# A state-space layer with a feed-forward layer: weight preparation cut into slices of other sizes, and two groups of instructions emitted at other places

## The edit

The split of the scan's result is emitted directly behind each of the two scans, and not behind both. The 56 items of preparation are cut at 0.32, 0.64 and 0.82 of the list, and not into four equal slices. In the loop after the stages, the addition on VectorE and the activation on ScalarE are emitted behind the six matmuls, and not ahead of them.

```diff
@@ emit_scan, and emit_split is gone
                 sc.step("vector", (lambda o, sp: (lambda e: e.tensor_copy(out=o, in_=sp)))(
                     carry[:, ncc:ncc + 1], Ht[ncc][:, SS - 1:SS]),
                     reads=[("Ht", ncc)], writes=[("carry", ncc)])
-
-            def emit_split(st, ncc):
-                pre = st < NS1 // 2
-                s2 = st % (NS1 // 2)
                 if not pre:
                     hi = H_hiF[ncc][:, s2 * SS:(s2 + 1) * SS]
                     lo = H_loF[ncc][:, s2 * SS:(s2 + 1) * SS]
...
             NSL = NS1
-            prep_slices = [prep_items[(len(prep_items) * i) // NSL:
-                                      (len(prep_items) * (i + 1)) // NSL]
+            _cw = [0.0, 0.32, 0.64, 0.82, 1.0]
+            prep_slices = [prep_items[int(len(prep_items) * _cw[i]):
+                                      int(len(prep_items) * _cw[i + 1])]
                            for i in range(NSL)]
...
                 emit_scan(st, 0)
                 emit_mmbu(st, 1)
                 emit_scan(st, 1)
-                emit_split(st, 0)
-                emit_split(st, 1)
                 emit_prep(prep_slices[st], pbufs)
...
                 for tt in range(NST):
                     for dc in range(DC):
                         bk = 2 + dc % 2
-                        uh = u_hiF[:, dc * TL + tt * ST: dc * TL + (tt + 1) * ST]
-                        ul = u_loF[:, dc * TL + tt * ST: dc * TL + (tt + 1) * ST]
-                        sc.step("vector", (lambda o, a, b2: (lambda e: e.tensor_tensor(
-                            out=o, in0=a, in1=b2, op=OP.add)))(usum[dc % 2][:, :], uh, ul),
-                            reads=[("uhit", tt), ("ulot", tt)], writes=[("usum", dc % 2)])
-                        sc.step("scalar", (lambda o, s, scl: (lambda e: e.activation(
-                            out=o, in_=s, func=AF.Identity, bias=0.0, scale=scl)))(
-                            t2b[dc % 2][:, :], usum[dc % 2][:, :], dp1_sb[:, dc:dc + 1]),
-                            reads=[("usum", dc % 2), "dp1"], writes=[("t2b", dc % 2)])
                         k = 0
...
                                 k += 1
+                        uh = u_hiF[:, dc * TL + tt * ST: dc * TL + (tt + 1) * ST]
+                        ul = u_loF[:, dc * TL + tt * ST: dc * TL + (tt + 1) * ST]
+                        sc.step("vector", (lambda o, a, b2: (lambda e: e.tensor_tensor(
+                            out=o, in0=a, in1=b2, op=OP.add)))(usum[dc % 2][:, :], uh, ul),
+                            reads=[("uhit", tt), ("ulot", tt)], writes=[("usum", dc % 2)])
+                        sc.step("scalar", (lambda o, s, scl: (lambda e: e.activation(
+                            out=o, in_=s, func=AF.Identity, bias=0.0, scale=scl)))(
+                            t2b[dc % 2][:, :], usum[dc % 2][:, :], dp1_sb[:, dc:dc + 1]),
+                            reads=[("usum", dc % 2), "dp1"], writes=[("t2b", dc % 2)])
```

## The program it belongs to

```python
# u: (4, 4096, 1024), N = 256, HIDDEN = 3072, SCALE = 1/127
lam = sigmoid(einsum('btd,nd->btn', u, Wl) + bl)
Bu = einsum('btd,nd->btn', u, Wb)
def step(h, inp):
    lam_t, bu_t = inp
    h = lam_t * h + bu_t
    return (h, h)
_, H = scan(step, h0, (lam, Bu))              # over time
y = einsum('btn,dn->btd', H, Wc) + u * Dp
x = layernorm(u + y)
gate = einsum('bsd,hd->bsh', x, w_gate * SCALE)   # int32 weights
up = einsum('bsd,hd->bsh', x, w_up * SCALE)
out = layernorm(x + einsum('bsh,dh->bsd', silu(gate) * up, w_down * SCALE))
```

## The kernel as it stood

| quantity | value |
|---|---|
| time, median of 2 runs | 1975.85 us (1884.73 and 2066.98) |
| the profiled execution's own time | 1881.87 us |
| its span on the slowest core (6) | 1880.3 us |
| spans of the 8 cores | 1866.9 to 1880.3 us |
| TensorE matmul busy | 1444.2 us (77%) |
| VectorE busy | 388.1 us (21%) |
| ScalarE busy | 408.3 us (22%) |
| the four stages and their preparation | 36.8 to 505.5 us |
| the loop after them begins | 506.5 us |

### Profiler output for the unedited kernel

The page is one execution under the profiler, slowest core; times in us unless marked ns, Lnnn a source line. Parts: engine busy times, 40 slices in busy tenths (PEclk is TensorE's granted clock), DMA queues, the critical chain, the costliest instruction groups (busy, mean ns, idle before and its releaser), DMA issues.

```text
span 1880.3 us, 19489 instructions; the slowest of 8 cores (1866.9 to 1880.3 us)
## 1 busy us (share of the span) xinstructions
PE 1444.2 (77%) x7216; PEld 715.4 (38%) x7216; DVE 388.1 (21%) x592; ACT 408.3 (22%) x539; POOL 91.0 (5%) x177
## 2 busy tenths in 40 slices
PE   3763938556463333999997999997999997999993
PEld 2442524333222323444443444443444443444441
DVE  2340210301153232122103122103211104111103
ACT  2342331422233444111101211101111002111001
POOL 0001010000000000000010000011000010000010
PEclk9885968768596565999998999997999997999996
DMA  4448273462500000222221322221322222222121
GB/s 108 144 129 163 68 153 71 85 139 42 132 1 1 0 1 0 96 76 77 75 71 56 103 78 78 74 73 59 98 76 76 73 73 84 78 75 79 51 73 51
DMA packets 85164, 142.84 MB, mean 76 GB/s; under 512 B 33360, under 2 KB 34384, under 8 KB 85072
## 3 DMA queue, kind: packets, MB, share of 16 engines
q1 hardware_dynamic: 35152, 70.27, 12.5%
q0 software_dynamic: 18048, 52.44, 12.3%
q10 hardware_dynamic: 31872, 18.88, 3.3%
HBM read 133.17 MB, written 27.26 MB: 85 GB/s over the span
## 4 chain that ended last, share of the span: by engine, by line
PE 65%; DMA 12%; DVE 9%; ACT 6%; issue 5%; DVEq 0%; ACTq 0%; POOL 0%; POOLq 0%; SPq 0%
PE pp L676 36%; PE pp L714 14%; DMA wbufd<-wdT_s 4%; PE ppA L448 2%; DMA cvgu<-wg 2%; PE ppB L470 2%; PE ppB L448 2%; PE ppA L470 2%; DMA cvgu<-wu 2%; DVE stat L232 2%; ACT x1tok L253 1%; ACT stgw L306 1%; DVE res L727 1%; ACT t2b L555 1%; PE pbf L279 1%
## 5 line engine op out<-in xcount | busy, mean ns | idle before, releaser
L676 PE MATMUL pp<-x1hi,wbufg 128*128 128x512 bf16 x768 | 296.3, 386 | 5.2 <-DMA wbufg<-wgT_s 5.2
L714 PE MATMUL pp<-hh_hi,wbufd 128*128 128x512 bf16 x768 | 290.9, 379 | 7.5 <-DMA wbufd<-wdT_s 5.7
L676 PE MATMUL pp<-x1lo,wbufg 128*128 128x512 bf16 x768 | 295.7, 385 | 0.0
L676 PE MATMUL pp<-x1lo,wbufu 128*128 128x512 bf16 x768 | 291.2, 379 | 0.0
L676 PE MATMUL pp<-x1hi,wbufu 128*128 128x512 bf16 x768 | 291.1, 379 | 0.0
L714 PE MATMUL pp<-hh_lo,wbufd 128*128 128x512 bf16 x768 | 291.0, 379 | 0.0
L686 DVE TENSOR_TENSOR hhf<-g_sb,pp 128x512 f32<-128x512 f32 x96 | 66.0, 687 | 460.0 <-PE pp L676 460.0
L692 ACT ACTIVATE hh_hi<-hhf 128x512 bf16<-128x512 f32 x96 | 60.4, 630 | 345.7 <-DVE hhf L686 345.7
L279 PE MATMUL pbf<-idbf,cvgu 128*128 128x128 bf16 x384 | 48.1, 307 | 112.5 <-DMA cvgu<-wg 55.8
L714 PEld LDWEIGHTS pp<-hh_hi,wbufd 128*128 128x128 bf16 x768 | 74.8, 97 | 120.9 <-issue 39.5
L676 PEld LDWEIGHTS pp<-x1hi,wbufg 128*128 128x128 bf16 x768 | 76.3, 99 | 98.9 <-issue 11.2
(11 more groups left out here) (103 smaller groups left out, 1411.2 us busy)
## 6 DMA issues: line engine op xcount, KB each, us to landing
wbufg<-wgT_s SPq DMA_DIRECT2D x96, 256.0 KB, 2.7
wbufu<-wuT_s SPq DMA_DIRECT2D x96, 256.0 KB, 2.7
wbufd<-wdT_s POOLq DMA_DIRECT2D x96, 256.0 KB, 2.9
utok<-u_pre SPq DMA_DIRECT2D x16, 512.0 KB, 5.2
utok<-u_main SPq DMA_DIRECT2D x16, 512.0 KB, 4.5
out<-x1tok POOLq DMA_DIRECT2D x16, 512.0 KB, 2.9
cvwd<-wd POOLq DMA_DIRECT2D x8, 768.0 KB, 10.7
cvgu<-wg POOLq DMA_DIRECT2D x24, 256.0 KB, 6.6
```

Of the source, the lines that this page charges most:

```text
L676: lambda e: e.matmul(o, l, r, start=st_, stop=sp_)))(
L714: lambda e: e.matmul(o, l, r, start=st_, stop=sp_)))(
```

## On the chip

The kernel needs nearly the same time, 0.37% less.

The changed kernel takes 1876.26 us (median of 31 runs) beside 1883.31 us for the kernel before (30 runs): the ratio is 0.9963, with a 95% interval of 0.9951 to 0.9974, so it is 7 us faster, by 5 to 9. It lies inside the predicted range and on the predicted side; 4 us less had been forecast.

The account below looks back on a forecast made before the run. Preparation was taken as bound by a chain of waits alternating between weight loads and short transposes and copies, with TensorE far from its limit. Borders gave 6 less 10, about 4 us less: from 1884.73 to 1880 us, between 1866 and 1896.

Parts of the forecast that it names:

- two terms: At the stage borders: two more gate/up pairs hidden, about 5 us each, and two more down loads exposed, about 3 each.
- where the work lies does not matter: Weight preparation: the 56 items and transfers stay the same, so work only moves from the last two stretches to the first.
- two more pairs of gate/up loads hidden under matmuls: At the new cuts, two more pairs of gate/up loads fall into a stage's matmuls, saving about 5 us each.
- two more down loads exposed: Two more down loads start inside a stretch, costing about 3 us each, the part the pair before them does not cover.
- The slower outcome of 1897 us: Whole kernel: the first two stretches lengthen by some 15 us more than the last two shrink, giving 1897 us.
- strongest way to a slower kernel: First two preparation stretches, DMA share already 0.78 and 0.82: slower loads, a net lengthening of some 15 us.
- The moved instructions were put at nothing: Scan split and loop: one subtraction fits ahead of the second scan, the loop's chain stays; no time was forecast for either.
- changes only VectorE's order: Scans: moving the split changes only the order on VectorE, with ScalarE's order as it was; no gain was counted.

Follow-up runs that it names:

- the order alone: The change with the old four equal slices of 14 put back, so only the moved instructions differ from the kernel before: 1879.32 us, ratio 0.9993.

## Review

### Why the prediction was right, with two terms too large

**The four equal slices cut anew: the mechanism was right, and it is the main cause.** The prediction said that where the work lies does not matter, and that the borders do: two more pairs of gate/up loads hidden under matmuls, two more down loads exposed (the change puts two of the three borders behind a block of down weights and the two gate/up blocks after it; before, and at the third border still, they stand behind a whole group of one and six). With the new slices alone the kernel's mean span over the cores fell by 4.9 (+-0.4) us, of 6.9 (+-0.7) for the whole change. In the time of the slowest core the share is less certain: 0.9985 of the time before for the slices alone, and 0.996 to 0.9963 for the change, 2.8 us of 7 with errors near 0.8. Two runs isolate the borders from the amount of work. With slices of 14, 21, 7 and 14 items, which move as much work to the first two stages as the change but keep every border behind a whole group, nothing was gained: 1.0007. With slices of 10, 14, 14 and 18, which move work the other way but put all three borders behind a down item and its first pair, it was 0.9957, or 8.6 us on the mean of the cores.

**The sizes of the two terms were both too large.** Two hidden pairs at 5 us and two exposed down loads at 3 us were to give 10 less 6, 4 us. Read as idle time of TensorE, the terms are even larger: in the profiled executions the waits for gate/up items fell from 101.2 to 85.5 us and those for down items rose from 14.2 to 28.2. But a wait's length is not its price. With borders directly behind a down item (slices of 15, 14, 14 and 13) three more down loads were waited for, and the kernel lost 1.5 (+-0.6) us, 0.5 for each. With the borders one pair further on, in slices of 10, 14, 14 and 18, it gained 8.6 (+-0.6) us, so a hidden pair is worth (8.6 + 1.5) / 3 = 3.4 us. At 2 x (3.4 - 0.5) the two borders come to 5.8 us, where 4.9 were measured. The forecast of 4 came near since the price of a hidden pair was 1.6 us too large and that of an exposed down load 2.5 us too large, and the two enter with opposite signs: that is partly luck. The slower outcome of 1897 us that it weighed is 15 us above the profiled execution's 1881.87, not above the 1884.73 from which the forecast was counted.

**No part of the gain is due to earlier work, and the first stretches' loads were not slowed.** The prediction's strongest way to a slower kernel was that the longer first stretches, where the DMA engines are busy for 0.8 of the time, get slower loads. The share rose only from 0.78 and 0.82 to 0.79 and 0.83, and a gate/up load there took 6.5 us to land, as before. The first two stretches grew from 107.8 to 134.0 us (mean of the cores) and the last two shrank from 113.2 to 83.1, so more was given back than taken.

**The moved instructions were put at nothing, and that missed about 2 us.** What was argued about them holds: the first subtraction (1.23 us) now lies in the second scan's wait, the loop's order on each engine and its chain are unchanged. Still the order alone took 1.9 (+-0.4) us off the mean of the cores, in the layer norm that comes long after it: 164.1 us and not 166.0, less 0.4 us lost in the loop. The early subtraction made three waits on VectorE needless, and all its later instructions moved up by three places in the program, off two places at which VectorE stalls on every core (the last section has them). With three waits that hold nothing up put back ahead of those scans, the layer norm took 166.0 us again and the kernel 1.0002 of before. The failing step is "changes only VectorE's order": it also changed how many instructions VectorE has (1,453 to 1,450).

**The clock gave a little as well.** After the old end of a stretch, 11 matmuls of the next stage begin 0.43 us apart on core 0, and after the new end 2, before they stand at 0.22 us. TensorE had just done 40 transposes, with waits of 1.25 us between them, instead of 16 with waits near 3 us. Those two distances are the two levels of the clock, 1.2 and 2.4 GHz, and the granted clock in the stretches is 0.52 to 0.55. Nine matmuls at 0.21 us are 1.9 us at this border on this core, but over all cores and borders the time between the stretches fell by only 1.5 us (157.6 to 156.1), and in the run of the slices alone by about 0.5. Core 0 is the widest case at this border, and this part is not separated by a run. The Trainium skill, in "TensorE: Matmul & The Clock Gate", section "What's actually happening", has these two levels and none between, depending on how busy TensorE has just been; the trace agrees.

### What to carry to other kernels

When work that streams through double buffers is cut into slices between other stages, the place of a cut matters more than the size of a slice: cut behind the items that are ready at once, so that the loads that would next be waited for run under the other stage. Here all three cuts behind a down item and its pair gave 8.6 us, while moving 7 items between stages at old borders gave nothing. Price a wait by a run that adds or removes it, since other waits move with it, and do not ascribe a difference of 0.1% to a reordering before the number of instructions has been held fixed.

### What the runs showed of the hardware

VectorE has short stalls at fixed places of its program. In the kernel before they stand ahead of the instructions numbered 444 and 572 of its program, counted from 0 and with the waits, which is 128 apart, in the second and the thirteenth of the layer norm's 16 groups. The second of them, on core 0, is seen in the timeline of VectorE, and the same instruction in the group before it for comparison:

```profile
700.58 0.16 DVE L243 RECIPROCAL rstd<-sdv 128x1 f32<-128x1 f32 x1 [0.49 <-ACT sdv L239]
...
711.19 0.16 DVE L243 RECIPROCAL rstd<-sdv 128x1 f32<-128x1 f32 x1 [0.84 <-ACT sdv L239]
```

Each stall is 0.35 us, on all 8 cores. Three instructions fewer shifted every instruction off those places, and the stalls of the layer norm went. Another one appeared in the loop before it, again 128 places ahead of 444: in the kernel before, number 316 is an addition that nothing waits for, and with three fewer it is one of the loop's chain, which now waits 1.34 us and not 0.99. That is the 0.4 us by which the loop became longer. It and the same instruction before it, with the order alone, core 0:

```profile
521.21 0.69 DVE L567 TENSOR_TENSOR res<-t2b,ppB 128x512 f32<-128x512 f32 x1 [0.99 <-ACT t2b L563]
...
523.83 0.69 DVE L567 TENSOR_TENSOR res<-t2b,ppB 128x512 f32<-128x512 f32 x1 [1.34 <-PE ppB L554]
```

The trace also shows the loading of the program itself. The page of the kernel before has, for one of two DMA queues of instructions on its core (packets, MB, share), 8 KB for each packet:

```profile
q14 instruction: 32, 0.26, 0.0%
```

And of the stretch from 590 to 610 us on core 0, with the first stall at 599.16, the view of the DMA queues has:

```profile
q14 instruction: 1, 0.01, 0.2%
```

This one packet starts 0.67 us after the stalled instruction; behind both stalls of the layer norm one starts 0.6 to 0.9 us later on all 8 cores. So the stalls stand where a further part of a program is loaded, most likely that of VectorE, which is where they occur; that the loading causes them is likely, and no run tries it. The Trainium skill, in "Runtime: NRT & Kernel Launch", section "Instruction fetch mechanics", says that an engine's program comes in by blocks of 16 KiB, 256 instructions, and that crossing a block costs little. Here the distance is 128 and the packet 8 KB, and a crossing is seen only where the engine is on the critical chain at that place.

Two stalls make 0.7 us, and the layer norm lost 1.9. Most of the rest lies in the groups' period. It is near 10.56 us at the start, and later 10.24 us, as the transposes ahead of each group run at the higher clock (on core 0 and from 590 to 745 us they take 405 and 409 ns on the mean in the kernel before, 386 and 382 ns with the order alone). In the kernel before, the second stall set it back to 10.56 us for the rest of the layer norm, three periods, each 0.3 us longer; the granted clock on core 0 is 0.66 from 660 to 700 us and 0.50 from 720 to 752. On all 8 cores of the six kernels with 1,453 instructions the last three periods are 10.55 to 10.57 us, and of the three with 1,450 they are 10.24 to 10.26. The start of ScalarE's activation in the groups, in the kernel before:

```profile
701.45 1.20 ACT L253 ACTIVATE x1tok<-ppB,nmr,rstd 128x1024 f32<-128x1024 f32 x1
712.06 1.20 ACT L253 ACTIVATE x1tok<-ppA,nmr,rstd 128x1024 f32<-128x1024 f32 x1
722.61 1.20 ACT L253 ACTIVATE x1tok<-ppB,nmr,rstd 128x1024 f32<-128x1024 f32 x1
```

and with the order alone:

```profile
700.95 1.21 ACT L253 ACTIVATE x1tok<-ppA,nmr,rstd 128x1024 f32<-128x1024 f32 x1
711.20 1.20 ACT L253 ACTIVATE x1tok<-ppB,nmr,rstd 128x1024 f32<-128x1024 f32 x1
721.44 1.21 ACT L253 ACTIVATE x1tok<-ppA,nmr,rstd 128x1024 f32<-128x1024 f32 x1
```

A stall of a third of a microsecond on one engine thus costs a clock level on another for the groups behind it. Why the clock follows the period so closely was not tried.
